# An encoder and a gated network on eight cores: the flag's computation moved ahead, and the two arms of TensorE's branch exchanged

## The chip, the cores and the metric

The kernel runs on the 8 cores of one Trainium2 chip, each with one of the eight batches; no core waits for another. The metric is the device time of one execution in microseconds, that of the slowest core.

## The reference

For each batch, x is 1024 tokens of 128 features. Two blocks follow each other:

```python
x = x + LN(encoder(LN(x)))     # encoder: sqrt(128)*x + position table, then 4 layers of
                               #   h = LN(x)*s+b; q,k,v = h@Wq+bq, ...; linear attention, 16 heads; x += attn@Wo+bo
                               #   h = LN(x)*s+b; x += relu(h@W1+b1)@W2+b2          (hidden size 512)
                               # and a last LN with scale and shift
x = x + LN(network(LN(x)))     # network: h = silu(x@w1*s1) * (x@w2*s2); h = gelu(h@h1*s); h = gelu(h@h2*s); h@w3*s
```

The weights of the network (w1_w, w2_w, h1_w, h2_w, w3_w) are drawn from -1, 0 and 1; their scales are separate arrays.

## The kernel before

The program is written for each engine by hand, in one block, with semaphores between the engines: what stands in an engine's function is what it executes, in that order. A core holds its 1024 tokens in SBUF, features on the partitions; most steps are done for two tiles of 512 tokens (t) or four segments of 256 (s).

Matmuls of the layers are computed from two parts each: a value's fp32r rounding (hhi, ahi, whi, fhi) and the rest (hlo, alo, wlo, flo). A product is hi*hi + lo*hi + hi*lo, three matmuls. The network's weights fw are split in the same way into fhi and flo, by ScalarE and GpSimd, in eleven slots of 512 columns spread over the encoder's layers. Weights of -1, 0 and 1 have no rest, so that flo is zero and the matmul with flo adds nothing. The kernel tests that while it runs: VectorE reduces each slot of flo to its largest magnitude (dve_low_max, L387) and turns these into 0 or 1 (dve_nonzero, L394); TensorE adds them up over the partitions with a matmul against ones into a PSUM bank (pe_flag, L733); VectorE reduces that to one integer in SBUF, flag (dve_flag, L399). TensorE's sequencer loads the integer into a register (value_load, L1442) and branches (L1443): pe_network(flo) computes the network with three matmuls for each product (L866, L868, L869), pe_network(None) with two (L866, L869). The other engines have no branch; they do the same work in either case.

Around the branch TensorE's order is: the last encoder layer's second product by segments (pe_w2_seg), with pe_final(0) and pe_final(1) ahead of its last segment; then pe_final(2), pe_flag, pe_final(3), eight warm-up matmuls (pe_warm_up, L547, ones by ones into a bank that nobody reads; KEEP_WARM is 8), the transposes of the first two normalized segments (pe_xnt, L850), a wait for the flag, four more warm-up matmuls, the load and the branch.

pe_final(s) (L750) multiplies a segment of the encoder's state by the final scale (L757) and sums its squares (L760). From these ScalarE makes rf, the inverse root of the variance (act_rf), VectorE makes u (dve_u, L814) and its statistics, then ru, the sum x1 in xt (L825), its statistics, rx, and the normalized xn (L836). TensorE transposes xn, ScalarE rounds it to hhi (act_xhi, L856) behind a load of its function table for silu (L1195), VectorE forms hlo (dve_xlo, L861), and with hlo of the first two segments TensorE's gated layer can begin (pe_gated, L875, waits for xlo_done). The first segments' chain stands ahead of the last two's on VectorE: u(2) and u(3) come between xn and xlo.

In the last encoder layer VectorE's order is: the largest magnitudes of the last slots, the low parts of relu (dve_relu_lo, L379, eight instructions), which TensorE's second product waits for, and three additions into the state (dve_add_ffn, L385); the test for nonzero comes right behind them.

At the end TensorE multiplies the output by the centring matrix (L993), VectorE normalizes and adds (L1009), SyncE stores four segments (L1068), and all engines meet (L1036).

Of the kernel before, what the change touches and what calls it, by code (L numbers as in the profile page):

```python
# [15 lines left out]
CORES, T, D, H, L, HID = 8, 1024, 128, 16, 4, 512  # L16
# [57 lines left out]
def encoder_ffn(nc, x, consts, embed, wpack, vecs, brow, fpack, out):  # L74
    with ExitStack() as ctx:
# [112 lines left out]
        KEYVALUE = (3, 0, 7, 4)  # L188
        DEN, OUT, W2OUT = (3, 0, 7, 4), (6, 3, 0, 2), (0, 0, 4, 5)
        Q = (1, 5)  # L190
        KVSUM, MBANK, CONSTS, FLAG, WARM = 2, 6, 7, 4, 5

        BLOCKS = ((0, 2, 3, 1), (0, 2, 3, 1))
        FOLD_COLS = (slice(OQ, OW1), slice(OW1, OW2))
# [192 lines left out]
        def dve_low_max(slots):  # L387

            dve = nc.vector
            for k in slots:  # L390
                dve.wait_ge(flo_done, k + 1)
                dve.tensor_reduce(lomax[:, k:k + 1], flo[:, k * NT:(k + 1) * NT], AXIS.X, ALU.max, apply_absolute_value=True).then_inc(lomax_done, 1)

        def dve_nonzero():  # L394
            dve = nc.vector
            dve.wait_ge(lomax_done, FSLOTS)
            dve.tensor_scalar(lomax[:, :], lomax[:, :], 0.0, None, ALU.not_equal).then_inc(nz_done, 1)
# [477 lines left out]
        def pe_gated(t, lo, blocks):  # L875
            pe = nc.tensor
            for m in blocks:
                n = KB * t + m
                if m == 0:
                    pe.wait_ge(xlo_done, SPT * (t + 1))  # L880
                if t == 0 and m in (1, 3):

                    pe.wait_ge(u_done, 3 if m == 1 else 4)
                if t == 1:

                    pe.wait_ge(gr_done, n - 1)
                for k, w0 in ((0, OG), (1, OU)):
                    w = slice(w0 + m * P, w0 + (m + 1) * P)
                    last = exact(pe, bank(gu_bank(t, m) + k), lo, w, hhi[:, tile(t)], hlo[:, tile(t)], True, True)
                last.then_inc(gu_mm, 1)  # L890
# [119 lines left out]
            last.then_inc(ob_done, 1)  # L1010

        def pe_network(lo):
            pe_gated(0, lo, range(KB))
            pe_hidden1(0, lo, range(KB - 1))
            pe_xnt(2)
            pe_xnt(3)
            pe_hidden1(0, lo, range(KB - 1, KB), range(2))
            pe_gated(1, lo, range(2))

            pe_hidden1(0, lo, range(KB - 1, KB), range(2, KB))  # L1020
            pe_gated(1, lo, range(2, KB))
            pe_hidden1(1, lo, range(2), range(2))
            pe_hidden1(1, lo, range(2), range(2, KB))
            pe_hidden1(1, lo, range(2, KB))
            pe_hidden2_first(lo)
            pe_hidden2(1, lo, range(2))
            pe_down(0, lo)
            pe_hidden2(1, lo, range(2, 3))
            pe_out_tokens(0)
            pe_out_tokens(1)  # L1030
            pe_hidden2(1, lo, range(3, KB))
            pe_down(1, lo)
            pe_out_tokens(2)
            pe_out_tokens(3)

        with nc.Block() as block:  # L1036
# [191 lines left out]
            def _(dve):  # L1228
# [19 lines left out]
                for l in range(L):  # L1248
                    new = f_slots(l - 1) if l >= 1 else ()
                    old = f_slots(l - 2) if l >= 2 else ()  # L1250
                    if l > 0:
                        dve_add_ffn(l - 1, 2)
                        dve_row_sums(l)
                        dve_hi(2 * l, 0)
                        dve_full(2 * l, 0)
                        dve_hi(2 * l, 1)
                        dve_add_ffn(l - 1, 3)
                        dve_full(2 * l, 1)
                        dve_low_max(old[2:3])
                    else:  # L1260
                        dve_hi(0, 0)
                        dve_embed(2)
                        dve_embed(3)
                        dve_qkv_lo(0)
                        dve_full(0, 0)
                        dve_hi(0, 1)
                        dve_full(0, 1)
                        dve_constants()
                        dve_fold_add(0, 1)
                    dve_hi(2 * l, 2)  # L1270
                    dve_full(2 * l, 2)
                    dve_low_max(old[3:])
                    if l == 0:
                        dve_row_sums(0)
                    if l == 1:
                        dve_final_scales()
                    dve_hi(2 * l, 3)
                    dve_full(2 * l, 3)
                    lo(dve, 2 * l, 3)
                    dve_kp(l, 0)  # L1280
                    dve_kp(l, 1)
                    dve_qp(l, 0)
                    if l == 0:
                        dve_plus(1)
                    dve_kp(l, 2)
                    dve_kp(l, 3)
                    dve_qp(l, 1)
                    dve_kv_masks(l)
                    if l < L - 1:
                        dve_fold_add(l + 1, 0)  # L1290
                    dve_kvt(l)
                    dve_low_max(new[:1])
                    dve_qz(l, 0)
                    dve_kvo(l)
                    dve_qz(l, 1)
                    dve_qz(l, 2)
                    dve_add_attn(l, 0)
                    dve_add_attn(l, 1)
                    dve_qz(l, 3)
                    dve_add_attn(l, 2)  # L1300
                    dve_add_attn(l, 3)
                    for s in range(SEGS):
                        dve_hi(2 * l + 1, s)
                        dve_full(2 * l + 1, s)
                    if l < L - 1:
                        dve_fold_add(l + 1, 1)
                    if l < L - 2:
                        folds(dve, l + 2)
                        dve_plus(l + 2)
                    dve_low_max(new[1:] if l == L - 1 else new[1:2])  # L1310
                    dve_relu_lo(l, 0)
                    dve_relu_lo(l, 1)
                    dve_add_ffn(l, 0)
                    dve_add_ffn(l, 1)
                dve_add_ffn(L - 1, 2)
                dve_nonzero()

                for s in range(SPT):
                    dve_u(s)
# [3 lines left out]
                    dve_x1_stats(s)  # L1323
                dve_xn(0)
                dve_xn(1)
                dve_flag()
                dve_u(2)
                dve_u(3)
                dve_xlo(0)
# [37 lines left out]
            def _(pe):  # L1367
# [12 lines left out]
                for l in range(L):  # L1380
# [46 lines left out]
                    if l < L - 1:  # L1427
                        pe_var(2 * l + 2, 0)
                        pe_var(2 * l + 2, 1)
                    if l == L - 1:  # L1430
                        pe_final(0)
                        pe_final(1)
                    pe_w2_seg(l, 3, l == L - 1)
                pe_final(2)
                pe_flag()
                pe_final(3)
                pe_warm_up(KEEP_WARM)
                pe_xnt(0)
                pe_xnt(1)
                pe.wait_ge(flag_done, 1)  # L1440
                pe_warm_up(KEEP_WARM // 2)
                general = pe.value_load(flag[0:1, 0:1], min_val=0, max_val=P)  # L1442
                with pe.If(general > 0):  # L1443
                    pe_network(flo)
                with pe.Else():
                    pe_network(None)


# [43 lines left out]
```

## Time and profile before

| what | value |
|---|---|
| time, median of 3 runs | 196.96 us (196.91 to 198.23) |
| time of the profiled execution | 197.41 us |
| its span on the slowest core (core 7) | 195.6 us |
| span of the fastest core (core 1) | 191.5 us |
| TensorE busy | 175.3 us, 90% of the span |
| VectorE busy | 143.1 us, 73% |
| ScalarE busy | 126.0 us, 64% |
| GpSimd busy | 72.8 us, 37% |

The span runs from the first to the last instruction of a core; the execution's own time has 1.8 us more around it. Rows of the trace name the engine (PE TensorE, PEld its weight loads, DVE VectorE, ACT ScalarE, POOL GpSimd, SP SyncE), the line of the kernel and the tiles. A q behind an engine's name (PEldq, SPq) marks what its sequencer does itself: registers, branches, waits. A matmul of full fp32 operands leaves two records, so that four warm-up matmuls stand as x8. "issue" is time in which an engine waited for nothing that the profile shows.

### The profile page before, as it was taken

What the parts mean: (1) busy time and instruction counts of PE and PEld (TensorE: products, weight loads), DVE (VectorE), ACT (ScalarE), POOL (GpSimd) and SP (SyncE); (2) the same over time, 40 slices, a digit from 0 to 9 for tenths busy, and PEclk for the clock granted to TensorE, in tenths of its full rate; (3) what the DMA queues carried; (4) which work ended last, traced back from release to release, by engine and by line L of the source; (5) the groups of instructions that cost most, each with busy time, mean ns of one, the idle gap of its engine ahead of it and who ended that gap; (6) DMA issues with size and microseconds to landing.
All of it is one profiled execution on the core that took longest, in us unless ns stands there. A gap on an engine that the chain in (4) does not pass through costs nothing.

```text
span 195.6 us, 3057 instructions; the slowest of 8 cores (191.5 to 195.6 us)
## 1 busy us (share of the span) xinstructions
PE 175.3 (90%) x954; PEld 144.7 (74%) x954; DVE 143.1 (73%) x374; ACT 126.0 (64%) x308; POOL 72.8 (37%) x95
## 2 busy tenths in 40 slices
PE   7259989999999999999999899999399989999970
PEld 7139876988878878878888767899277667888850
DVE  1648887898888898888889877979629655555264
ACT  2234857776796766795887777646236179998561
POOL 8032542735674654575566437000307120000020
PEclk9757999999999999999999999999859999999999
DMA  4999305000004000000000000000000000000012
GB/s 104 275 310 348 150 3 163 1 0 3 0 5 157 5 0 0 0 2 3 0 0 0 5 0 0 0 3 2 3 3 3 0 0 2 0 3 0 0 38 69
DMA packets 2618, 8.13 MB, mean 42 GB/s; under 512 B 420, under 2 KB 932, under 8 KB 2472
## 3 DMA queue, kind: packets, MB, share of 16 engines
q1 hardware_dynamic: 2312, 7.62, 12.3%
q10 hardware_dynamic: 288, 0.28, 0.8%
q8 instruction: 10, 0.16, 0.3%
q14 instruction: 8, 0.07, 0.1%
HBM read 7.38 MB, written 0.52 MB: 40 GB/s over the span
## 4 chain that ended last, share of the span: by engine, by line
PE 60%; DVE 21%; ACT 6%; DMA 5%; issue 4%; POOL 1%; DVEq 0%; SPq 0%; ACTq 0%; POOLq 0%
PE bank L866 8%; PE bank L588 8%; PE bank L869 8%; DMA wall<-wpack 5%; DVE alo L379 5%; PE bank L576 4%; PE bank L673 4%; PE bank L656 3%; PE bank L647 3%; PE bank L695 3%; PE bank L696 2%; PE bank L622 2%; PE bank L620 2%; PE bank L621 2%; PE bank L704 2%
## 5 line engine op out<-in xcount | busy, mean ns | idle before, releaser
L330 POOL TENSOR_TENSOR hlo<-hf,hhi 127x256 fp32r<-127x256 f32 x28 | 20.5, 741 | 18.7 <-DVE hf L323 17.9
L588 PE MATMUL bank<-sq,ones 128*128 128x256 f32 x64 | 20.0, 413 | 1.5 <-DVE fold L276 1.0
L519 POOL TENSOR_TENSOR wlo<-wall,whi 128x512 fp32r<-128x512 f32 (+1 forms) x11 | 13.3, 1208 | 19.5 <-ACT whi L416 19.5
L450 ACT ACTIVATE bank<-bank 128x256 f32<-128x256 f32 x32 | 11.7, 365 | 12.9 <-PE bank L588 12.5
L379 DVE SCALAR_TENSOR_TENSOR alo<-bank,ahi 128x512 fp32r<-128x512 f32 x32 | 19.4, 678 | 0.0
L492 ACT ACTIVATE ahi<-bank 128x512 fp32r<-128x512 f32 x32 | 16.5, 603 | 3.6 <-PE bank L704 3.6
L313 DVE TENSOR_TENSOR hhi<-xc,bank 127x256 fp32r<-127x256 f32 x32 | 13.4, 418 | 7.2 <-ACT bank L455 6.8
L866 PE MATMUL bank<-ahi,fhi 128*128 128x512 f32 x40 | 16.0, 400 | 1.5 <-DVE g L905 0.8
L695 PE MATMUL bank<-hhi,whi 128*128 128x256 f32 x64 | 17.2, 304 | 0.1
L431 ACT ACTIVATE sq<-xc 128x256 f32<-128x256 f32 x27 | 11.0, 415 | 9.7 <-DVE xc L385 6.3
L620 PE MATMUL bank<-ahi,whi 128*128 128x256 f32 (+1 forms) x48 | 16.5, 343 | 0.5 <-DVE alo L379 0.5
L869 PE MATMUL bank<-alo,fhi 128*128 128x512 f32 x40 | 15.6, 391 | 0.0
L696 PE MATMUL bank<-hhi,wlo 128*128 128x256 f32 x64 | 15.6, 280 | 0.0
L622 PE MATMUL bank<-alo,whi 128*128 128x256 f32 (+1 forms) x48 | 15.3, 318 | 0.0
L621 PE MATMUL bank<-ahi,wlo 128*128 128x256 f32 (+1 forms) x48 | 15.3, 318 | 0.0
L588 PEld LDWEIGHTS bank<-sq,ones 128*128 128x128 f32 x64 | 10.7, 197 | 4.9 <-ACT sq L431 3.5
L540 POOL TENSOR_TENSOR flo<-fw,fhi 128x512 fp32r<-128x512 f32 x11 | 13.8, 1278 | 0.0
L955 ACT ACTIVATE g<-bank,vec 128x512 f32<-128x512 f32 x16 | 11.5, 720 | 3.3 <-PE bank L869 3.2
L695 PEld LDWEIGHTS bank<-hhi,whi 128*128 128x128 f32 x64 | 12.0, 188 | 1.5 <-DVE hf L323 0.8
L866 PE MATMUL bank<-ghi,fhi 128*128 128x512 f32 x32 | 12.6, 395 | 0.0
L869 PE MATMUL bank<-glo,fhi 128*128 128x512 f32 x32 | 12.6, 392 | 0.0
L455 ACT ACTIVATE bank<-bank 128x256 f32<-128x256 f32 x32 | 11.9, 373 | 0.6
(154 smaller groups left out, 492.2 us busy)
## 6 DMA issues: line engine op xcount, KB each, us to landing
fw<-fpack SPq DMA_DIRECT2D x1, 2816.0 KB, 19.1
wall<-wpack SPq DMA_DIRECT2D x4, 448.0 KB, 7.1
wall<-wpack SPq DMA_DIRECT2D x4, 320.0 KB, 7.5
xt<-x SPq DMA_DIRECT2D x2, 256.0 KB, 4.7
emb<-embed SPq DMA_DIRECT2D x1, 512.0 KB, 7.8
out<-ob SPq DMA_DIRECT2D x4, 128.0 KB, 1.9
cst<-consts ACTq DMA_DIRECT2D x1, 256.0 KB, 6.6
br<-brow SPq DMA_DIRECT2D x4, 3.5 KB
```

The source lines that it names most:

```text
L330: engine.tensor_tensor(feats(hlo)[:, seg(s)], product, feats(hhi)[:, seg(s)], ALU.subtract).then_inc(lo_done[s], 1)
L379: dve.scalar_tensor_tensor(alo[:, m, tile(t)], bank(4 * t + m), 0.0, ahi[:, m, tile(t)], ALU.max, ALU.subtract).then_inc(rlo_done, 1)
L492: act.activation(ahi[:, m, tile(t)], bank(4 * t + m), ACT.Relu).then_inc(rhi_done, 1)
L540: pool.tensor_tensor(flo[:, w], fw[:, w], fhi[:, w], ALU.subtract).then_inc(flo_done, 1)
L588: pe.matmul(rstd(j, s), ones[:, :], sq[:, seg(s)], start=True, stop=True).then_inc(var_done, 1)
L620: pe.matmul(out_ap, lhi, rhi, start=start, stop=False)
L621: pe.matmul(out_ap, llo, rhi, start=False, stop=False)
L622: return pe.matmul(out_ap, lhi, rlo, start=False, stop=stop)
L695: pe.matmul(o, whi[:, l % 2, w1_cols(m)], hhi[:, seg(s)], start=s % SPT == 0, stop=False)
L696: pe.matmul(o, wlo[:, l % 2, w1_cols(m)], hhi[:, seg(s)], start=False, stop=False)
L866: pe.matmul(out_ap, fhi[:, w], xh, start=start, stop=False)
L869: return pe.matmul(out_ap, fhi[:, w], xl, start=False, stop=stop)
```

## The change

Four things are changed.

1. VectorE tests for nonzero in the last layer right behind the last magnitudes, ahead of the low parts of relu, and reduces the flag right behind the layer's last addition, ahead of the final norms.
2. TensorE's pe_flag stands ahead of pe_final(0), and writes to bank 7 instead of bank 4.
3. The load and the branch follow pe_final(3) directly. The transposes of the first two segments and four warm-up matmuls ahead of them are now inside both arms; the eight warm-up matmuls ahead of the transposes are gone, and none stands between the transposes and the gated layer.
4. The condition is turned round (general < 1), so that the arm without flo is the first.

```diff
-        KVSUM, MBANK, CONSTS, FLAG, WARM = 2, 6, 7, 4, 5
+        KVSUM, MBANK, CONSTS, FLAG, WARM = 2, 6, 7, 7, 5
...
         def pe_network(lo):
+            pe_warm_up(KEEP_WARM // 2)
+            pe_xnt(0)
+            pe_xnt(1)
             pe_gated(0, lo, range(KB))
...
                     dve_low_max(new[1:] if l == L - 1 else new[1:2])
+                    if l == L - 1:
+                        dve_nonzero()
                     dve_relu_lo(l, 0)
                     dve_relu_lo(l, 1)
                     dve_add_ffn(l, 0)
                     dve_add_ffn(l, 1)
                 dve_add_ffn(L - 1, 2)
-                dve_nonzero()
+                dve_flag()
...
                 dve_xn(0)
                 dve_xn(1)
-                dve_flag()
                 dve_u(2)
...
                     if l == L - 1:
+                        pe_flag()
                         pe_final(0)
                         pe_final(1)
                     pe_w2_seg(l, 3, l == L - 1)
                 pe_final(2)
-                pe_flag()
                 pe_final(3)
-                pe_warm_up(KEEP_WARM)
-                pe_xnt(0)
-                pe_xnt(1)
                 pe.wait_ge(flag_done, 1)
-                pe_warm_up(KEEP_WARM // 2)
                 general = pe.value_load(flag[0:1, 0:1], min_val=0, max_val=P)
-                with pe.If(general > 0):
+                with pe.If(general < 1):
+                    pe_network(None)
+                with pe.Else():
                     pe_network(flo)
-                with pe.Else():
-                    pe_network(None)
```

TensorE around the branch, in the kernel before: bank5 is the warm-up's, bank7 and bank0 take the transposes of xn, and the last two rows are the first arm's beginning.

```order
L547 MATMUL bank5<-ones 128x128 x8
L850 MATMUL bank7<-cst,xn 128x128 [waits xn_done]
L850 MATMUL bank7<-cst,xn 128x128
L850 MATMUL bank0<-cst,xn 128x128 [waits xn_done]
L850 MATMUL bank0<-cst,xn 128x128
L547 MATMUL bank5<-ones 128x128 [waits flag_done]
L547 MATMUL bank5<-ones 128x128 x3
L1442 TENSOR_LOAD flag
L1442 ISA x2
L1443 COMPARE_AND_BRANCH
L866 MATMUL bank0<-hhi,fhi 128x512 [waits xlo_done]
L868 MATMUL bank0<-hhi,flo 128x512
```

And the same place of the change; the first two rows are the end of pe_final(3).

```order
L760 MATMUL bank6<-ones,sq 128x2 [waits sq_done3]
L760 MATMUL bank6<-ones,sq 128x2
L1442 TENSOR_LOAD flag [waits flag_done]
L1442 ISA x2
L1443 COMPARE_AND_BRANCH
L547 MATMUL bank5<-ones 128x128 x4
L850 MATMUL bank7<-cst,xn 128x128 [waits xn_done]
L850 MATMUL bank7<-cst,xn 128x128
L850 MATMUL bank0<-cst,xn 128x128 [waits xn_done]
L850 MATMUL bank0<-cst,xn 128x128
L866 MATMUL bank0<-hhi,fhi 128x512 [waits xlo_done]
L869 MATMUL bank0<-hlo,fhi 128x512
```

The load and the branch have moved ahead of the transposes and warm-up matmuls, and behind the branch the rows are those of the arm without flo (no L868).

VectorE in the last layer and at the start of the final norms, as a difference (with a + what the change adds, with a - what it takes away):

```order
 L392 TENSOR_REDUCE lomax<-flo 128x1 x2
-L379 SCALAR_TENSOR_TENSOR alo<-bank,ahi 128x512 x8
-L385 SCALAR_TENSOR_TENSOR xc<-bank,cent,xc 128x256 x3
 L397 TENSOR_SCALAR lomax<-lomax 128x11
+L379 SCALAR_TENSOR_TENSOR alo<-bank,ahi 128x512 x8
+L385 SCALAR_TENSOR_TENSOR xc<-bank,cent,xc 128x256 x3
+L402 TENSOR_REDUCE flag<-bank 1x1
 L814 SCALAR_TENSOR_TENSOR u<-bank,rf,bfin 128x128 x2
```

The test (L397) has moved ahead of the eight low parts of relu and three additions, and the reduction of the flag (L402) has come into its old place.

The end of TensorE's first arm in the change:

```order
L993 MATMUL bank6<-gdown,yf 128x128
L1443 UNCONDITIONAL_BRANCH
L547 MATMUL bank5<-ones 128x128 x4
L850 MATMUL bank7<-cst,xn 128x128 [waits xn_done]
L850 MATMUL bank7<-cst,xn 128x128
```

The arm that runs is now followed by a jump over the other arm; in the kernel before the arm without flo was the last code ahead of the block's end.

## Rows read from the trace of the kernel before

**Rows 1.** The page's busy times: us, share of the span, instructions.

```profile
PE 175.3 (90%) x954; PEld 144.7 (74%) x954; DVE 143.1 (73%) x374; ACT 126.0 (64%) x308; POOL 72.8 (37%) x95
```

**Rows 2.** Chain that ended last, core 7, in order of time: start, us, what.

```profile
137.98 0.76 DVE hlo L861 x2
138.74 2.82 issue
141.56 0.79 PE bank L866
```

**Rows 3.** TensorE's register instructions, core 7: ns, first and last start.

```profile
L1442 PEldq TENSOR_LOAD <-flag x1: 491/491/491, 137.0 to 137.0; - x1
...
L1443 PEldq COMPARE_BRANCH  x1: 3592/3592/3592, 137.9 to 137.9; - x1
```

**Rows 4.** The same branch on core 5.

```profile
L1443 PEldq COMPARE_BRANCH  x1: 3889/3889/3889, 137.3 to 137.3; - x1
```

**Rows 5.** Windows, core 7: busy PE, PEld, DVE, ACT, POOL; PEclk, DMA share, GB/s.

```profile
138.50:139.00 0.50, 0.00 (x0) 0.00 (x0) 0.50 (x3) 0.00 (x0) 0.00 (x0) 1.00 0.14 33
...
140.50:147.00 6.50, 5.44 (x13) 4.28 (x14) 1.65 (x3) 1.89 (x3) 1.19 (x3) 0.50 0.01 3
```

**Rows 6.** First gated matmul of core 2 and of core 0, and a window of core 0.

```profile
139.61 0.79 PE L866 MATMUL bank<-hhi,fhi 128*128 128x512 f32 x1 [3.10 <-issue]
...
139.53 0.50 PE L866 MATMUL bank<-hhi,fhi 128*128 128x512 f32 x1 [3.06 <-issue]
...
139.50:146.00 6.50, 5.59 (x23) 4.26 (x24) 4.34 (x5) 3.57 (x6) 2.73 (x3) 1.00 0.02 5
```

**Rows 7.** Spans and mean granted clock of two cores.

```profile
core 0: 193.0 us, clock 0.981
...
core 7: 195.6 us, clock 0.955
```

**Rows 8.** What the engines do at the block's end (L1036), core 7.

```profile
L1036 POOLq EVENT_SEMAPHORE  x2: 17/17/17, 195.4 to 195.5; - x2
...
L1036 PEldq DRAIN  x1: 925/925/925, 190.2 to 190.2; - x1
...
L1036 SPq COMPARE_BRANCH  x1: 33/33/33, 195.2 to 195.2; - x1
```

**Rows 9.** Timeline of TensorE, core 7: start, us, line, tiles [idle before].

```profile
129.43 0.51 PE L760 MATMUL bank<-ones,sq 128*128 128x2 f32 x4
...
133.40 0.37 PE L737 MATMUL bank<-lomax,ones 128*128 128x11 f32 x2
133.62 0.69 PE L757 MATMUL bank<-gfin,xc 128*128 128x128 f32 x4
134.15 0.51 PE L760 MATMUL bank<-ones,sq 128*128 128x2 f32 x4
...
136.94 0.44 PE L850 MATMUL bank<-cst,xn 128*128 128x128 f32 x2 [0.17 <-DVE xn L836]
137.21 1.06 PE L547 MATMUL bank<-ones 128*128 128x128 f32 x8
```

**Rows 10.** Timeline of ScalarE and VectorE, core 7.

```profile
130.03 0.15 ACT L767 ACTIVATE rf<-bank 128x2 f32<-128x2 f32 x1
...
136.26 1.28 ACT L1195 ACT_TABLE_LOAD   x1
136.79 0.15 DVE L402 TENSOR_REDUCE flag<-bank 1x1 int32<-1x11 f32 x1
136.87 1.10 DVE L814 SCALAR_TENSOR_TENSOR u<-bank,rf,bfin 128x128 f32<-128x128 f32 x4
...
144.39 0.75 DVE L905 SCALAR_TENSOR_TENSOR g<-bank,vec,sg 128x512 f32<-128x512 f32 x1 [4.34 <-ACT sg L898]
```

**Rows 11.** Timeline of the last layer's second product, core 7.

```profile
122.93 4.86 DVE L379 SCALAR_TENSOR_TENSOR alo<-bank,ahi 128x512 fp32r<-128x512 f32 x8
...
128.63 0.28 PE L620 MATMUL bank<-ahi,whi 128*128 128x256 f32 x1
```

## The prediction

> **What bounds the kernel now.** I read the page's engine totals first, then the cores, the chain of waits in order of time, the timeline around the branch, and the register instructions of TensorE. TensorE is busy for 90% of the span [rows 1], so a stretch in which it stands still is lost unless something else was late anyway. The chain has one such stretch: the last half of the normalized input, hlo, is ready at 138.74 us, and the first matmul of the gated layer starts at 141.56; between them stand 2.82 us of "issue", in which nothing in the trace is waited for but the instruction stream [rows 2]. The register instructions say what it is: the load of the flag starts at 137.0, the compare-and-branch at 137.9 and holds the sequencer for 3.59 us [rows 3]. The other cores have the same: 3.89 us on core 5 [rows 4]. In the windows, 16 KB arrive inside the wait (33 GB/s over 0.5 us at 138.5 to 139.0, where no tile is loaded) [rows 5]. So the branch waits for code: the weights' low parts are all zero, the flag is 0, and in the kernel before the arm without flo is the second, behind the whole of the first.
>
> The second loss is TensorE's clock. On core 7 the granted clock is 0.50 from 140.5 to 147.0, that is 1.2 GHz, after TensorE had stood still since 138.27; on core 0, whose wait was 3.06 us, it stays 1.00 [rows 5, 6]. From its first gated matmul to the end core 7 takes 195.6 - 141.56 = 54.0 us and core 0 193.0 - 139.53 = 53.5 [rows 2, 6, 7], so the slow clock costs this slowest core some 0.6 us. Five cores begin the layer at the slow clock (2 to 5 and 7; core 2's first matmul takes 0.79 us, core 0's 0.50) [rows 6].
>
> **The change part by part.**
>
> The arms. The arm that runs now stands directly behind the compare; with the test turned round it is reached without leaving the sequence. The trace of before has no untaken branch on TensorE. The bounds are SyncE's branch to the place next to it, 0.03 us [rows 8], and TensorE's own, 3.59 to 3.89 us. I take the lower end: what fills the higher one is a transfer of code, and code in sequence has come in all through the program: the chain of waits shows no second gap of this kind. What hides even a dearer one is the place: the transposes follow only when xn is there.
>
> By the Trainium skill ("Runtime: NRT & Kernel Launch", section "Instruction fetch mechanics") code is prefetched in sequence only, and a taken branch to a place outside the two pages held has to fetch its target first. That would make the new branch nearly free, and it speaks against the change at the other end: the arm that runs now ends with a jump over the general arm, which has to fetch as well.
>
> When the branch comes. It is behind pe_final(3), whose last group starts at 134.15 and ends at 134.66 [rows 9]. The sequencer runs ahead of the array (the load at 137.0 began while four warm-up matmuls, 1.06 us, were still to run [rows 3, 9]), so the load starts between about 133.8, soon after that segment's first matmul at 133.62, and 134.7. Load, register work and compare take 137.9 - 137.0 = 0.9 us: the branch is through at 134.7 to 135.6. Four warm-up matmuls follow, 1.06 us, until 135.8 to 136.7. The transposes wait for xn: the second pair starts at 136.94, released by VectorE [rows 9], so they shift by 0.2 us at most, and ScalarE could not take them sooner: its table load runs from 136.26 to 137.54 [rows 10]. Eight warm-up matmuls ahead of the transposes and four behind go; they ran in waits.
>
> The flag. Its matmul leaves its place between pe_final(2) and (3), where it took 133.62 - 133.40 = 0.22 us [rows 9], and now stands ahead of pe_final(0), whose sums end at 129.43 + 0.51 = 129.94 and release ScalarE's rf at 130.03 [rows 9, 10]. From rf on VectorE's chain to xn has almost no slack, so the 0.22 us count nearly in full: 0.17 us, bounds 0 and 0.22. Later matmuls lose nothing, as the 0.22 come back before pe_final(3). The not-equal test on eleven columns (counted like the flag's reduction of eleven, 0.15 us [rows 10]) moves ahead of the eight low parts of relu. These end at 122.93 + 4.86 = 127.79, and TensorE's last block starts at 128.63 [rows 11]: the cover of 0.84 us holds; without it the 0.15 us would go to the second layer's output. VectorE's reduction of the flag, 0.15 us, takes the slot that the test has left, in a wait for rf, and no longer stands between xn and u(2) [rows 10]: that gives back about 0.08 us ahead of hlo.
>
> The jump at the end. TensorE's last drain starts at 190.2, and the engines meet at 195.4 [rows 8]; the slack is 5.2 us less the 0.93 of the drain, which would fall inside the fetch. A jump of 3.6 to 3.9 us ends at 193.8 to 194.1 on this scale. It costs nothing while it is under 5 us.
>
> The sum. First gated matmul: hlo at 138.74, plus 0.17, minus 0.08, plus 0.05 to start: 138.9 instead of 141.56, a gain of 2.7 us. What is late next is the chain xn, table load, hhi, hlo. The statistics of segments 2 and 3 on VectorE lay in the wait; now they lie beside the first gated matmuls. VectorE had then been idle for 4.34 us when the first gate came [rows 10]; of these 2.7 go with the wait and some 0.7 with the faster clock, and 0.9 are left. The clock: TensorE now stands still in pieces, the longest from the transposes (137.5) to 138.9, 1.4 us, so I expect it to stay at 2.4 GHz: 0.6 us more on core 7. Together 3.3 us: the profiled execution would go from 197.41 (span 195.6) to 194.1. That execution is 0.45 us above the median of 196.96; on the median I forecast 193.7 us.
>
> **The rivals.**
>
> The clock falls all the same. The twelve warm-up matmuls that bridged two waits are four, and TensorE is idle for some 3 us in all between 134.7 and 138.9. For it: five cores did lose their clock here. Against it: the longest wait is less than half of those, and core 0 kept it through 3.06 us. It leaves the 2.7 us alone: 194.3 us.
> The page "TensorE: Matmul & The Clock Gate" of the Trainium skill, Part 1, says that the array's default is throttled and that activity releases it; by that the removed matmuls are a loss on their own, and this rival is what it would cost.
>
> No change: the stall stays, at a better place. If a branch refills the stream whichever way it goes, then with the load at 133.9 it ends at 138.4, warm-up at 139.5, transposes at 140.3 (0.44 a pair), and hhi and hlo, which no longer overlap it, need 0.7 more and the start: 141.1 to 141.6. The time would be 196.7. Against it: the 16 KB block arrives only where the target was far.
>
> Slower: the same stall, and the load waits until the array has drained. Then the branch starts at 134.66 + 0.9 = 135.6 and ends at 139.3 on average; TensorE has stood still for 4.6 us, the clock is 1.2 GHz as on five cores before, warm-up and transposes take 3.7 instead of 1.86 us, then 0.8 for hhi and hlo: 143.8, 2.2 to 2.5 us later than now, 199.3 us. It decides from the point where the stall is longer than 141.56 - 135.6 - 1.06 - 0.8 - 0.75 = 3.4 us at full clock, that is just where the present stall lies. Against it: that the load ran ahead of four matmuls.
>
> That the change does not do what it says would be a flag that isn't 0: the trace has only L866 and L869, never L868, so the second arm is the one that runs.
>
> **How the numbers follow.** Forecast 0.78; clock falls 0.11; stall stays, no change, 0.06; slower 0.03; the last 0.02 for an end or a start that I have not seen. The forecast's own range is 193.0 to 194.4: the flag's shift is 0 to 0.22 us, and the stall differs between cores by 0.5 us (3.4 to 3.9), so the slowest core may win 0.3 more or less. The range with the clock's rival, and a part of the untaken branch's bounds, is 192.8 to 195.2. A measurement of this kernel tells about 1%, 2 us, from no change. Faster by over 1% (under 195.0): the forecast and the clock's rival, 0.89; within 1%: 0.08; slower: 0.03.
>
> **What would show it.** In the profile after: the compare-and-branch of L1443 lasts under 0.2 us and starts before 135.7; the idle time ahead of the first L866 is a wait for hlo and not "issue"; that matmul starts near 138.9 on a core like core 7; the clock reads 1.00 from 140 to 147; a second branch record of some 3.6 us stands on TensorE near 187 with nothing behind it. A first gated matmul after 140.5, or a long branch record at 135, would make the forecast wrong; one at 138.9 with 0.5 in the clock's column would make it 194.3.

## The result: a gain of 1.1 us instead of 3.3

The changed kernel takes 196.09 us (median, 195.61 to 211.95 over 11 runs), the kernel before in the same rounds 197.58 us (196.57 to 198.23). The ratio is 0.9943, with a 95% interval of 0.9919 to 0.9967: a gain of 1.1 us by the ratio (the medians differ by 1.5; the execution of 211.95 us was a disturbed one and the comparison leaves it out). The forecast was 193.7 us with a range up to 195.2. The time is outside it, on the slow side, and it is within 1% of no change. Of the 2.4 us between forecast and result 0.6 lie in the kernel before: the forecast started from the 196.96 us of three runs, and in these rounds it took 197.58. The other 1.8 us are gain that did not come.

### The profile after

The page of the changed kernel, profiled in an execution of 196.55 us, core 4 the slowest:

```profile
span 194.8 us, 3026 instructions; the slowest of 8 cores (191.2 to 194.8 us)
...
PE 172.3 (88%) x938; PEld 141.2 (72%) x938; DVE 143.8 (74%) x374; ACT 125.9 (65%) x308; POOL 72.7 (37%) x95
```

Sixteen records of TensorE are gone, which are the eight warm-up matmuls [rows 1]. Its register instructions on core 4 (ns; first and last start):

```profile
L1442 PEldq TENSOR_LOAD <-flag x1: 485/485/485, 134.1 to 134.1; - x1
...
L1443 PEldq COMPARE_BRANCH  x2: 85/1766/3448, 135.0 to 187.2; - x2
```

There are now two branch records. The first, at 135.0 us, is the compare that is not taken: 85 ns, where it had been 3592 [rows 3]. The second, at 187.2 us, is the jump over the general arm: 3448 ns. TensorE's timeline on core 4, from the flag's matmul to the first gated one and then the network's second pair of transposes:

```profile
129.23 0.29 PE L737 MATMUL bank<-lomax,ones 128*128 128x11 f32 x2
...
135.16 1.15 PE L547 MATMUL bank<-ones 128*128 128x128 f32 x8 [0.27 <-issue]
136.73 0.44 PE L850 MATMUL bank<-cst,xn 128*128 128x128 f32 x2 [0.42 <-DVE xn L836]
137.36 0.44 PE L850 MATMUL bank<-cst,xn 128*128 128x128 f32 x2 [0.19 <-DVE xn L836]
139.20 0.50 PE L866 MATMUL bank<-hhi,fhi 128*128 128x512 f32 x1 [1.40 <-DVE hlo L861]
...
151.52 0.44 PE L850 MATMUL bank<-cst,xn 128*128 128x128 f32 x2 [0.71 <-DVE xn L836]
```

The wait ahead of the first gated matmul is 1.40 us and ends with hlo; it was "issue" of 2.8 to 3.1 us [rows 2, 6]. The chain of waits on core 4 has the order that was named as next in line, the table load, hhi, hlo:

```profile
136.68 1.28 ACT L1198
137.97 0.39 ACT hhi L856
...
138.39 0.77 DVE hlo L861 x2
...
139.20 0.50 PE bank L866
```

The end of the program, the stores of core 4 (ns; first and last issue; landing) and the engines' meeting:

```profile
L1071 SPq DMA_DIRECT2D out<-ob x4: 332/338/347, 186.2 to 190.4; - x4
...
DMA to landing us min/median/max: 1.9/1.9/4.0
```

```profile
L1039 PEldq DRAIN  x1: 68/68/68, 190.7 to 190.7; - x1
L1039 SPq COMPARE_BRANCH  x1: 33/33/33, 194.4 to 194.4; - x1
```

TensorE comes to the end at 190.7 us, 3.7 us ahead of SyncE, which waits for the last store. That store took 4.0 us from issue to landing instead of 1.9.

### Where the time went

I cut every core's execution at three points that both kernels have: A from the start of the final norms in the last layer (pe_final(0) before, the flag's matmul ahead of it after) to the first gated matmul; B from there to the second pair of transposes inside the network (L850, pe_xnt(3)); C from there to the end. The gated layer is the network's first layer, which starts with that matmul. In us:

```
       A before  A after   B before  B after   C before  C after
core 0   12.31     9.98     12.32     13.88     41.15     42.99
core 1   12.47     9.97     12.23     13.69     41.10     41.10
core 2   12.38     9.97     12.93     12.09     41.16     42.90
core 3   12.41     9.98     12.96     13.88     41.11     43.07
core 4   12.72     9.97     12.94     12.32     41.10     43.28
core 5   12.84     9.98     12.95     12.33     41.13     42.91
core 6   12.35     9.98     11.91     13.70     41.53     41.13
core 7   12.57     9.98     12.94     12.16     41.10     43.14
mean     12.51     9.98     12.65     13.01     41.17     42.57
```

A gains 2.5 us on average, which is what was forecast. B loses 0.4, and C loses 1.9 us on six of eight cores. The sum, 0.8 us, is that of the mean spans (193.5 to 192.8). From the slowest core to the slowest (7 before, 4 after) the changes are 2.6, 0.6 and -2.2 us, and core 4 reached A 0.24 us later than core 7 had: 0.8 us, the difference of the spans, 195.6 to 194.8.

**C, the end.** The windows of core 4 show what comes over the DMA engines when every compute engine has finished (busy PE, PEld, DVE, ACT, POOL; PEclk, DMA share, GB/s):

```profile
190.50:191.80 1.30, 0.00 (x0) 0.00 (x0) 0.00 (x0) 0.00 (x0) 0.00 (x0) 1.00 0.58 195
191.80:192.30 0.50, 0.00 (x0) 0.00 (x0) 0.00 (x0) 0.00 (x0) 0.00 (x0) 0.85 0.12 33
192.30:193.20 0.90, 0.00 (x0) 0.00 (x0) 0.00 (x0) 0.00 (x0) 0.00 (x0) 0.50 0.01 1
193.20:194.00 0.80, 0.00 (x0) 0.00 (x0) 0.00 (x0) 0.00 (x0) 0.00 (x0) 0.50 0.05 9
```

and those of core 1, where C did not change:

```profile
190.40:191.60 1.20, 0.00 (x0) 0.00 (x0) 0.00 (x0) 0.00 (x0) 0.00 (x0) 0.50 0.64 219
191.60:192.40 0.80, 0.00 (x0) 0.00 (x0) 0.00 (x0) 0.00 (x0) 0.00 (x0) 0.50 0.07 20
```

The single packets of the DMA trace say what these are. The last two stores have 288 packets on 16 engines. On core 1 all of them run between 190.46 and 191.59 us, and a 16 KB block of code follows at 191.90. On core 4, 279 run from 190.72 to 191.78, then the 16 KB block of code from 192.26 to 193.20, and only behind it, from 193.19 to 193.90, the other 9: one engine's share of one store (144 over 16 engines is 9). The span ends with them. On all six cores where C is long it is the fourth store that lands late, 3.6 to 4.0 us after its issue, while the third lands in 1.8 to 1.9; and on all six its last 9 packets begin within 0.02 us of the end of that block. Both cores fetch two blocks there: one 1.0 to 1.3 us after the jump began, which is its target, and one after it has ended.

**B, the clock and a wait of VectorE.** On six cores (0 to 3, 6 and 7) the clock falls from 2.4 to 1.2 GHz between 0.04 and 1.05 us after the first gated matmul, and is back within 4.5 us of it. On core 0 it is low from the start of this window:

```profile
136.30:139.30 3.00, 3.00 (x7) 2.43 (x8) 1.38 (x9) 0.69 (x1) 1.79 (x4) 0.50 0.00 0
```

Only cores 4 and 5 keep 1.00. (In the kernel before, it was low on seven cores here, all but core 0.) The price differs: B is 12.3 at full clock, 12.1 on cores 2 and 7 and 13.7 to 13.9 on cores 0, 1, 3 and 6. What parts the latter is VectorE's xt (L825), between the gates that TensorE's next layer waits for; core 4's VectorE and GpSimd:

```profile
142.75 2.64 DVE L825 SCALAR_TENSOR_TENSOR xt<-u,ru,xt 128x128 f32<-128x128 f32 x2
```

```profile
142.65 2.60 POOL L917 TENSOR_TENSOR alo<-g,ahi 128x512 fp32r<-128x512 f32 x2 [0.80 <-ACT ahi L912]
```

The two instructions take 2.64 us on six of the cores and 1.61 on 2 and 7. GpSimd's two run from 142.65 to 145.25, and xt ends at 145.39, right behind them. On cores 2 and 7, where the clock falls latest, about 1 us into the layer, GpSimd's two stand apart, and only one of them lies beside xt.

### The profile page after: what moved, and what is told of

The parts are those of the page before. It is cut to its first block, busy times and chain, and to the rows that moved or that the text cites. A ratio compares the mean times of both kernels' runs of the same rounds, so it can differ in the third digit from the quotient of the medians.

```text
span 194.8 us, 3026 instructions; the slowest of 8 cores (191.2 to 194.8 us)
## 1 busy us (share of the span) xinstructions
PE 172.3 (88%) x938; PEld 141.2 (72%) x938; DVE 143.8 (74%) x374; ACT 125.9 (65%) x308; POOL 72.7 (37%) x95
## 4 chain that ended last, share of the span: by engine, by line
PE 60%; DVE 21%; ACT 7%; DMA 5%; issue 3%; POOL 1%; DVEq 0%; SPq 0%; ACTq 0%; POOLq 0%
PE bank L866 8%; PE bank L588 8%; PE bank L869 7%; DMA wall<-wpack 5%; DVE alo L379 5%; PE bank L576 4%; PE bank L673 4%; PE bank L656 3%; PE bank L647 3%; PE bank L695 3%; PE bank L696 2%; PE bank L622 2%; PE bank L621 2%; PE bank L620 2%; DVE xt L825 2%
## 5 line engine op out<-in xcount | busy, mean ns | idle before, releaser
L588 PEld LDWEIGHTS bank<-sq,ones 128*128 128x128 f32 x64 | 10.7, 197 | 4.9 <-ACT sq L431 3.5
L455 ACT ACTIVATE bank<-bank 128x256 f32<-128x256 f32 x32 | 11.9, 373 | 0.6
```

The source lines that it names most:

```text
L588: pe.matmul(rstd(j, s), ones[:, :], sq[:, seg(s)], start=True, stop=True).then_inc(var_done, 1)
```

## The experiments

My theory from these rows: the compare costs nothing any more; C is lost to the code transfers of the jump at the arm's end, which meet the last stores; B is lost where the clock falls while xt stands behind GpSimd. The rivals: C is lost because TensorE itself comes late to the end, or is a matter of the final stage whatever the code does; the gain of A is that of the earlier flag, not that of the exchanged arms; the fall of the clock has nothing to do with the removed warm-up matmuls. Each experiment is compared with the kernel before on its own chip: 197.23 us (23 runs) for the first four, 197.73 us (9 runs) for the others.

**The jump later.** TensorE waits for the third of VectorE's output groups before it leaves the arm.

```diff
             pe_out_tokens(3)
+            nc.tensor.wait_ge(yst_done, 3)
```

> The change, with one wait more: at the end of an arm TensorE waits for the output statistics of segment 2 (yst_done, 3) before its jump, some 1 us later than now. Measure: the tail, from the second pair of transposes inside the network (L850) to the end of the span; 41.1 us on all cores before, 42.9 to 43.3 on six cores of the change and 41.1 on cores 1 and 6. Theory, code transfer against store: the jump fetches two 16 KB blocks; the second is asked for as the jump ends, 3.4 to 3.7 us after it began, and holds back one DMA engine's 9 packets of the last stores, which are issued in that moment. With the jump 1 us later the stores are ahead of it: tail 41.1 on all eight cores, all 288 packets of the last pair together, time 194.3 us (1.8 under the change). Rival, the store is late for another reason (memory, the order of the output's own packets): tail stays 43 on most cores, time 196.1. Second rival, TensorE itself becomes the last at the block's end: its jump ends at 191.7 on a core whose stores land at 192.4, so this would need a jump of over 4.3 us; time 195.

Measured: 194.66 us (6 runs), ratio 0.9867 (0.9826 to 0.9908). C is 41.07 to 41.25 on all eight cores. The jump costs what it did, but starts later; core 3's branches, landing times and windows:

```profile
L1444 PEldq COMPARE_BRANCH  x2: 85/1710/3336, 132.8 to 187.5; - x2
```

```profile
DMA to landing us min/median/max: 1.8/1.8/1.9
```

```profile
190.00:191.20 1.20, 0.00 (x0) 0.00 (x0) 0.00 (x0) 0.00 (x0) 0.00 (x0) 1.00 0.64 219
191.20:192.00 0.80, 0.00 (x0) 0.00 (x0) 0.00 (x0) 0.00 (x0) 0.00 (x0) 0.84 0.10 20
```

All packets of the stores come in one piece, and the second code block behind them, as on core 1 of the change. That a later TensorE makes an earlier end refutes the rival in which TensorE comes late.

**No far jump.** The general path is left out: the second arm holds only two warm-up matmuls, so that the jump goes to a place near by. (With a flag of 0 the output needs nothing of it.)

```diff
                 with pe.Else():
-                    pe_network(flo)
+                    pe_warm_up(2)
```

> The change, with the second arm (the general one, which this data never takes) cut to two warm-up matmuls; so the general path is left out, and the jump at the end of the first arm goes a few instructions ahead instead of some 290. Theory, code transfer against store: the jump takes under 0.2 us, no block of code is fetched behind it, tail 41.1 us on all cores, time 194.3. Rival, the jump costs the same whatever its length: a branch record of 3.4 us and a tail of 43 on most cores, time 196.1. The first gated matmul comes where it comes in the change, 10.0 us after the flag's matmul (L737).

Measured: 194.23 us (6 runs), ratio 0.9832 (0.9786 to 0.9879). The jump on core 2 takes 180 ns, and the instruction queue moves 8 blocks of 16 KB where it moved 10 on core 4 of the change:

```profile
L1443 PEldq COMPARE_BRANCH  x2: 80/130/180, 134.2 to 187.6; - x2
```

```profile
q8 instruction: 8, 0.13, 0.3%
```

C is 41.06 to 41.15 on all cores, again no store is late. With the same place, the same computation and no code to fetch the 1.9 us are gone, so they belong to the fetch. The two edits reach the same C, one by removing the transfers and one by moving them.

**The general arm first again, everything else as changed.**

```diff
-                with pe.If(general < 1):
-                    pe_network(None)
-                with pe.Else():
-                    pe_network(flo)
+                with pe.If(general > 0):
+                    pe_network(flo)
+                with pe.Else():
+                    pe_network(None)
```

> The change with the arms in the order of before (general > 0 first): the branch stays at its early place, the arm that runs is again the far one, and there is no jump at its end. Theory, a far target costs a fetch wherever the branch stands, and the transposes queue behind it: branch record 3.4 to 3.9 us, starting 5.8 us after the flag's matmul, and first gated matmul 5.8 + 3.5 + 1.1 + 0.9 + 0.8 = 12.1 us after it, against 10.0 in the change and 8.2 + (the flag's matmul stood 4.1 later) in before; tail 41.1. Time: 2.1 later at the branch, 1.9 won back at the end, 196.3 us at the full clock, up to 198 where the clock falls over the 3.5 us. Rival, the early place alone gives the gain: first gated matmul at 10.0, time 194.3.

Measured: 198.38 us (10 runs), ratio 1.005 (1.0023 to 1.0077): 0.5% slower than before. The branch takes 3431 to 3951 ns again, now at 132 to 134 us. On core 6, the branch and the chain:

```profile
L1443 PEldq COMPARE_BRANCH  x1: 3711/3711/3711, 133.3 to 133.3; - x1
```

```profile
133.20 3.89 issue
137.08 2.07 PE bank L547 x8
139.16 0.44 PE bank L850 x2
...
140.94 0.79 PE bank L866
```

A is 13.2 to 13.6 us, over 1 us more than the 12.1 expected, mainly because the clock had fallen in the stall on seven cores and 0.4 us behind it on core 0 (the warm-up of 1.06 us takes 2.07, on core 0 1.82). C is 41.1 us, as in the kernel before: without the jump no store is late. The gain of A is thus not one of the early flag. Moving the branch ahead alone would have made the kernel slower, in the way of the prediction's third rival: the stall in a place where it covers nothing.

**Only the arms exchanged, everything else as before.** The condition is turned round in the kernel before; the flag, the transposes and the warm-up matmuls stay.

> The kernel before with nothing changed but the order of the arms (and the condition). Flag, transposes and warm-up matmuls stay where they were. Theory, the whole gain at the branch comes from the arm's place, and the move of the flag adds nothing: branch record under 0.1 us at 137.9 on a core like core 7, that is ahead of hlo at 138.74, first gated matmul at 138.8 on that scale; since twelve warm-up matmuls still stand around the transposes, the longest wait is 0.5 us, the clock stays at 1.00 and from the first gated matmul to the second pair of transposes it takes 12.3 us on all cores (11.9 to 13.9 in the change). Tail 43 on most cores as in the change. Time 195.6. Rival, the early branch is needed: first gated matmul after 139.5 on that scale, time 197 or more.

Measured: 195.71 us (10 runs), ratio 0.9899 (0.9859 to 0.9938). The timeline of core 0:

```profile
136.88 0.44 PE L850 MATMUL bank<-cst,xn 128*128 128x128 f32 x2 [0.17 <-DVE xn L836]
137.16 1.06 PE L547 MATMUL bank<-ones 128*128 128x128 f32 x8
138.73 0.51 PE L866 MATMUL bank<-hhi,fhi 128*128 128x512 f32 x1 [0.52 <-DVE hlo L861]
```

A is 9.79 us on all cores, 0.19 less than in the change, of which 0.14 are the flag's matmul at the start of A. The wait for hlo is 0.52 us instead of 1.40, since four warm-up matmuls stand ahead of it; the clock stays at 1.00 on all cores and B is 12.3 on all. C is late on cores 0 and 6 (43.1 and 43.3), the slowest two, with spans of 194.2 and 192.8, and 41.1 to 41.2 on the others.

**What decides on which cores the store is late.** The change, this kernel and the one with xt moved (below) have the same end, with 24 cores. For each I took the end of the jump minus the issue of the third store:

```
C 42.9 to 43.3 (13 cores): 0.67 0.70 0.71 0.74 0.75 0.76 0.78 0.79 0.80 0.81 0.82 0.87 0.89 us
C 41.1 to 41.2 (11 cores): 0.96 0.97 0.98 0.99 0.99 1.03 1.04 1.09 1.17 1.17 1.23 us
jump later (e1, 8 cores):  1.53 to 1.97 us, C 41.07 to 41.25
```

The groups don't overlap. By the jump's length the line is between 3.60 and 3.67 us: the shorter jumps are the dear ones. The first packet of the third store comes 0.78 to 0.83 us after its issue, so a jump is dear that ends from 0.16 us ahead of this packet to 0.11 us behind it, and free from 0.14 us behind it. The store that suffers is the fourth, issued 0.52 us behind the third: on all 13 cores the third lands in time, and the fourth's last 9 packets begin within 0.02 us of the end of the second block of code. That is shown. That the block is asked for when the jump has ended, that one DMA engine serves its queues in the order of arrival, and that its 9 packets wait out the request (the block's record itself lasts only 0.9 to 1.4 us), fits this but is inferred.

**The jump later, and the warm-up matmuls back in both arms.** The change, with:

```diff
+            nc.tensor.wait_ge(yst_done, 3)
...
-            pe_warm_up(KEEP_WARM // 2)
+            pe_warm_up(KEEP_WARM)
             pe_xnt(0)
             pe_xnt(1)
+            pe_warm_up(KEEP_WARM // 2)
```

> The late jump of the run before (TensorE waits for the statistics of segment 2 before it leaves its arm), and in both arms the warm-up matmuls of the kernel before: eight ahead of the transposes and four between these and the gated layer. Theory, the clock falls in the change because those matmuls are gone (on five of eight cores somewhere within 3 us of the first gated matmul): the wait ahead of the gated layer shrinks from 1.41 to 0.5 us or less, the clock reads 1.00 on all eight cores, and from the first gated matmul to the second pair of transposes all take 12.3 us, where the change has 11.9 to 13.9. First gated matmul at 10.0 us after the flag's matmul. Tail 41.1. Time 193.9, some 0.5 under the late jump alone. Rival, the clock falls for what lies before (the layer's end) or at random: still 0.5 to 0.9 in the window on some cores, and 13.5 to 13.9 us there; time 194.6.

The "five of eight" cores in this expectation is a miscount: the clock fell on six. Measured: 193.91 us (4 runs), ratio 0.9809 (0.978 to 0.9838). Core 3's timeline:

```profile
133.82 2.04 PE L547 MATMUL bank<-ones 128*128 128x128 f32 x16 [0.28 <-issue]
...
136.29 1.06 PE L547 MATMUL bank<-ones 128*128 128x128 f32 x8
137.86 0.50 PE L866 MATMUL bank<-hhi,fhi 128*128 128x512 f32 x1 [0.51 <-DVE hlo L861]
```

A is the same 9.98 us; the granted clock is 1.00 on all eight cores, where it had fallen on six, and on four in the kernel with the late jump alone; B is 12.3 on all. The other profiles say the same: with the four warm-up matmuls of the change the clock fell on 16 of 32 cores (the change, the jump later, the short second arm, and xt moved, below); with the twelve of the kernel before, and the arms exchanged, it fell on none of 32 (this kernel, only the arms exchanged, and the two below that start from the kernel before). So the removed warm-up matmuls are what the clock was lost with. The Trainium skill ("TensorE: Matmul & The Clock Gate", Part 1) has it that the array is throttled by default and that activity releases it; the runs agree.

**The kernel before, arms exchanged and the jump later.** No flag or branch is moved ahead: e4's edit with e1's.

> The kernel before with the arms exchanged and the late jump, nothing else: flag and branch stay late. Theory, this has all that the change can give at the branch, without the 0.2 us of the flag's matmul ahead of rf and with the warm-up matmuls: first gated matmul 5.38 us after the flag's matmul (9.8 on the scale on which the change has 9.98), 12.33 us to the second transposes on all cores, tail 41.1 on all. Time 193.5. Rival, the jump's wait or the late load costs something that the early branch would save: time 194.3 or more.

Measured: 193.82 us (4 runs), ratio 0.9805 (0.9769 to 0.9841), on the same chip as the preceding experiment's 0.9809. B is 12.31 to 12.34 and C 41.06 to 41.42 on all cores. The computation of the flag ahead, and the branch ahead of the transposes, add nothing that can be measured; the whole gain is that of the exchanged arms.

**xt between the first two gates.** The change, with VectorE's x1 of segment 2 one gate earlier, before GpSimd's L917 begins.

```diff
                 dve_gate(0, 0)
-                dve_gate(0, 1)
                 dve_x1(2)
+                dve_gate(0, 1)
                 dve_gate(0, 2)
```

> The change with one move on VectorE: x1 of segment 2 (L825) stands ahead of the gate of block 1 instead of behind it. Now its two instructions take 2.64 us (normal: 0.58) where GpSimd runs its two subtractions (alo, L917, 1.3 us each) back to back, and 1.6 where these stand apart. Theory, VectorE's instruction with two operands in SBUF waits until GpSimd's instruction beside it has ended: moved ahead, x1 ends before GpSimd begins, takes 0.6 us, the gate of block 2 comes 2 us sooner, and from the first gated matmul to the second transposes it takes 10.9 instead of 12.3 us at full clock (the rest is TensorE's own work), 12.3 instead of 13.7 where the clock falls. Time 194.9 against 196.1 of the change, with the tail of 43 as there. Rival, x1 waits for ru from GpSimd and would wait in the new place too: an idle time ahead of L825 of 1 us or more, and no gain or a loss.

Measured: 194.86 us (4 runs), ratio 0.986 (0.983 to 0.9891). Core 3's VectorE, then its GpSimd:

```profile
140.77 0.61 DVE L825 SCALAR_TENSOR_TENSOR xt<-u,ru,xt 128x128 f32<-128x128 f32 x2
...
143.48 0.75 DVE L905 SCALAR_TENSOR_TENSOR g<-bank,vec,sg 128x512 f32<-128x512 f32 x1 [0.93 <-ACT sg L898]
```

```profile
142.37 1.30 POOL L917 TENSOR_TENSOR alo<-g,ahi 128x512 fp32r<-128x512 f32 x1 [1.62 <-ACT ahi L912]
```

xt takes 0.61 us instead of 2.64, and L905, which reads one operand from PSUM, keeps its usual 0.75 us where it overlaps with L917 (the last experiment's rows have two of them in 1.59 us beside it). B is 10.7 at full clock (10.9 expected) and 11.6 to 11.9 on the three cores where the clock fell. C is late on five cores. The wait is then one for GpSimd's instruction, not VectorE's own work: on core 4 of the change xt's two instructions took 1.33 and 1.38 us, each beside one L917, and here 0.34 and 0.35. The Trainium skill ("SBUF — State Buffer", section "SBUF: two separate sides") says that a VectorE instruction with two SBUF inputs and a GpSimd instruction that reads SBUF lock each other out of a port pair for the whole of an instruction; the three durations agree: 0.6 us free, 1.6 beside one L917 of 1.3, 2.64 beside two in a row.

**Both, on the kernel before.** Arms exchanged, jump later, xt moved.

> All three together on the kernel before: arms exchanged, late jump, x1 of segment 2 ahead of the gate of block 1. If the three costs are separate places of one path they add: first gated matmul as with the arms alone, 10.9 us to the second transposes, tail 41.1 on all cores: time 192.2, 2.5% under the kernel before. Rival, the time won on VectorE is lost again on TensorE, whose hidden layer is then the bound from 144 on: 11.6 us or more and time 193.0.

Measured: 192.47 us (5 runs, 192.19 to 192.81), ratio 0.9732 (0.9706 to 0.9758). The page, and core 2's VectorE and GpSimd:

```profile
span 190.7 us, 3058 instructions; the slowest of 8 cores (188.0 to 190.7 us)
```

```profile
141.49 0.60 DVE L825 SCALAR_TENSOR_TENSOR xt<-u,ru,xt 128x128 f32<-128x128 f32 x2
142.01 1.59 DVE L905 SCALAR_TENSOR_TENSOR g<-bank,vec,sg 128x512 f32<-128x512 f32 x2
```

```profile
142.31 2.55 POOL L917 TENSOR_TENSOR alo<-g,ahi 128x512 fp32r<-128x512 f32 x2 [0.79 <-ACT ahi L912]
```

B is 10.6 to 10.7 us and C 41.1 to 41.4 on all cores. This kernel is faster than both: 5.3 us less than before, where the change gave 1.1.

The runs side by side; A, B and C are the range over the eight cores of the profiled execution:

```
kernel                             us      ratio    A            B            C
before (first rounds)            197.58    1        12.3-12.8    11.9-13.0    41.1-41.5
the change                       196.09    0.9943   9.98         12.1-13.9    41.1-43.3
change, jump later               194.66    0.9867   9.98         11.9-13.9    41.1-41.3
change, short second arm         194.23    0.9832   9.98         12.1-13.9    41.1-41.2
change, general arm first        198.38    1.005    13.2-13.6    12.9-14.0    41.1
before, arms exchanged           195.71    0.9899   9.79         12.3         41.1-43.3
change, jump later, warm-up      193.91    0.9809   9.98         12.3         41.1-41.4
before, arms, jump later         193.82    0.9805   9.79         12.3         41.1-41.4
change, xt moved                 194.86    0.986    9.98         10.7-11.9    41.2-43.2
before, arms, jump, xt moved     192.47    0.9732   9.79         10.6-10.7    41.1-41.4
```

## Why the prediction missed

**The untaken branch: right.** It was put at the lower end of its bounds, 0.03 us, and it took 0.085 on every core. The rule of the Trainium skill that was weighed there ("Runtime: NRT & Kernel Launch", section "Instruction fetch mechanics": code comes in sequence, and a taken branch out of the pages held waits for its target) agrees with all three prices: 0.085 us not taken, 0.18 to a near target, 3.3 to 4.0 to a far one.

**The load and the branch ahead of the transposes: right.** The branch was to be through at 134.7 to 135.6 us; on core 4 it starts at 135.0. The load begins at 134.1, before the array has drained (pe_final(3) ends at 134.9 there).

**The flag: 0.1 us off.** Its matmul was to cost 0.17 us and VectorE's reduction to give back 0.08; between the kernels with the flag early and late stand 0.19 us (9.98 against 9.79). The matmul's price was right, and of the 0.08 nothing is seen. As the earlier place gained nothing else, the move is a small loss.

**The first gated matmul: right.** The gain was put at 2.7 us; core 7 has 12.57 - 9.98 = 2.6, the cores 2.3 to 2.9.

**The clock: wrong on six cores of eight.** The step "I expect it to stay at 2.4 GHz", from a longest pause of 1.4 us, had the pause right (1.40) and the conclusion wrong. The rival, "the clock falls all the same", came true on these six; its price, 0.6 us, was that of [rows 2, 6, 7], and it came to 1.4 to 1.6 us where xt stood behind two L917 at 1.2 GHz. On the slowest core, 4, the clock stayed, and so the forecast's 0.6 us were there (12.94 to 12.32). That is luck of the core and not the step's merit. On average B has lost 0.4 us where 0.6 was to be won.

**The jump at the end: the step that failed.** "It costs nothing while it is under 5 us" compared TensorE's arrival (190.7 us measured on core 4) with the engines' meeting (194.4). This slack is real and was never used up. What was left out is that the jump puts two transfers of 16 KB on the DMA engines that store the result, in the last 4 us of a program whose span ends with a store. The length of the jump was right (3.6 to 3.9 forecast, 3.4 to 3.7 measured), its cost was not: 0 forecast, 1.9 us measured on six cores of eight, 2.2 on the slowest. The prediction itself had both halves: a block of 16 KB inside the wait [rows 5], and the sentence that the new end has to fetch as well. The end was priced as a wait of one engine only.

The forecast's 3.3 us less the 2.2 of the end leave 1.1 us, which is what the ratio gives. That the two agree so closely is in part luck, since the slowest core, 4, was one of the two that kept the clock; the mean over the cores is a gain of 2.5 in A and losses of 0.4 in B and 1.4 in C, 0.8 us together. With both missed steps mended, the jump later and the warm-up matmuls back, the kernel gains 3.8 us (197.73 to 193.91), so the gain that was forecast was there to be had. The range had no case in which the end costs something, except 0.02 for "an end or a start that I have not seen".

**What stays open.** Why the jump takes 3.37 us on one core and 3.94 on another, and so which cores pay: in the 24 cores it ends 1.2 to 1.5 us after its target's block has arrived, and what brings that block sooner or later is not known. Why one engine holds its 9 packets until the block of code is through. Why the clock falls on some cores and not on others with the same pause of 1.40 us. Why the fourth store waits and not the third. Moving the general arm out of the line, so that neither branch is far, was not tried; it would show whether the late jump leaves anything.

## What to carry to other kernels

Put the arm that usually runs directly behind the compare, and then follow its end as well: a jump over a long second arm fetches code, and its blocks share DMA engines with whatever is being stored; either delay it until the last stores are on their way, or keep the target near. Price a step by each resource it touches and not by the engine that waits: this jump was free for TensorE and dear for SyncE's store. Take one half of a change by itself: here exchanging two arms was all the gain, and moving the branch ahead cost the warm-up matmuls that had kept the clock.

## What the hardware showed that I had not expected

- A longer jump is the cheaper one. The store is late where the jump ends 0.67 to 0.89 us after the third store's issue (13 cores), and on time from 0.96 us (11 cores and, with the jump later still, all 8). A delay of the jump by some 0.9 us (from 0.75 on core 4 of the change to 1.64 on core 3 of e1) takes 1.9 us from the end.
- Behind a far jump's target a second block of 16 KB is fetched, 0.7 to 1.6 us after the jump has ended, even where the program has only its last instructions left. It is this one that the 9 packets stand behind. The kernel before has it too, behind its far branch: 0.6 to 1.2 us after the branch's end on all eight cores (core 7: at 142.15), where no store was near.
- The clock of 1.2 GHz costs nearly nothing in one place and 1.4 to 1.6 us in the same place on another core: 12.1 us for B with xt at 1.6 us, 13.7 to 13.9 with xt at 2.64, and 12.3 at 2.4 GHz with xt at 2.64. The order in which two other engines meet decides what a slow TensorE costs.
